# Two pairs of gated units ahead of the third scans, and key-value products formed head by head

## The edit

In each tile of stage one that has gated units behind it, VectorE forms two of the three pairs of units ahead of the third scans (point C) and one behind them; before it was one ahead and two behind. In stage two each product of 128 keys by 128 decayed values for a pair of heads becomes two products of 64 by 64, one for each head; the first writes partitions 0 to 63 of the bank, the second partitions 64 to 127, at the places that VectorE reads. The blocks off the diagonal are no longer formed.

```diff
--- before.py
+++ after.py
@@ -1341,11 +1341,11 @@
             if g == 1:
                 normalize_out(l, t)
             if behind(g):
-                hidden(*behind(g), 0)
+                for b in range(HIDDEN_BANKS - 1):
+                    hidden(*behind(g), b)
             scans((l, t, "C"))
             if behind(g):
-                for b in range(1, HIDDEN_BANKS):
-                    hidden(*behind(g), b)
+                hidden(*behind(g), HIDDEN_BANKS - 1)
             weigh_states((l, t, "B"))
             if g != 1:
                 normalize_out(l, t)
@@ -1836,8 +1836,10 @@
             for i in range(2):
                 bank = BK.claim(pe, ("u", t, i))
                 for j in range(4):
-                    pair = slice((4 * i + j) * P, (4 * i + j + 1) * P)
-                    last = mm(bank[:, j * P:(j + 1) * P], k[:, t, pair], vt[:, pair], True, True)
+                    for half in range(2):
+                        rows, at = slice(half * LD, (half + 1) * LD), j * P + half * LD
+                        head = slice((4 * i + j) * P + half * LD, (4 * i + j) * P + (half + 1) * LD)
+                        last = mm(bank[rows, at:at + LD], k[:, t, head], vt[:, head], True, True)
                 close(last)
 
         def scores(t):
```

## The computation

```python
x = L0_attn_x                                        # (8, 512, 256)
xn = layernorm(x)
x = x + ssm(xn) + local_attention_layers(xn)         # stage one
xn = layernorm(x)
x = x + linear_attention(xn) + routed_ffn(xn)        # stage two

# ssm: 16 states for each of 512 channels, a scan over the tokens
h = a_t * h + bx_t
y = einsum('bdn,bn->bd', h, c_t)

# each of two layers of local attention ends with gated units
h = h @ w1 + b1
a, g = split(h, 2)
h = a * gelu(g)
x = x + h @ w2 + b2

# linear_attention: 16 heads of 64, one 64x64 state for each head
o_t = einsum('bhd,bhde->bhe', q_t, state) * g_t
state = A * state + b_t * (k_t[:, None] * v_t[None, :])
```

## Baseline

| | |
|---|---|
| median of 3 runs | 428.6 us (428.52 to 428.9) |
| profiled execution | 427.42 us |
| span of its slowest core | 425.6 us (all cores 422.4 to 425.6) |
| mean granted TensorE clock | 0.98 to 0.996 |
| TensorE products busy | 395.3 us, 93% |
| VectorE busy | 290.7 us, 68% |
| ScalarE busy | 260.4 us, 61% |
| GpSimd busy | 237.6 us, 56% |
| chain that ended last | TensorE 65%, VectorE 20%, ScalarE 6% |

### Its profile

The page is one execution under the profiler, slowest core; times in us unless marked ns, Lnnn a source line. Parts: engine busy times, 40 slices in busy tenths (PEclk is TensorE's granted clock), DMA queues, the critical chain, the costliest instruction groups (busy, mean ns, idle before and its releaser), DMA issues.

```text
span 425.6 us, 6367 instructions; the slowest of 8 cores (422.4 to 425.6 us)
## 1 busy us (share of the span) xinstructions
PE 395.3 (93%) x2268; PEld 263.4 (62%) x2268; DVE 290.7 (68%) x492; ACT 260.4 (61%) x594; POOL 237.6 (56%) x133
## 2 busy tenths in 40 slices
PE   8989879779999989999998989999999999899997
PEld 4423445547758567775867877445444457687776
DVE  5653588798999999999998797901664036834641
ACT  1868566668788796887879686433373442724312
POOL 0183285885898999989899985400321014240520
PEclk9987989969999999999999999999999999999999
DMA  7620105314045340011539272000000000000000
GB/s 201 205 51 1 53 25 127 133 41 171 2 136 143 118 149 14 26 26 37 69 132 291 55 248 87 1 0 2 0 0 0 2 1 0 2 2 14 12 2 25
DMA packets 17117, 27.67 MB, mean 65 GB/s; under 512 B 1903, under 2 KB 11950, under 8 KB 17086
## 3 DMA queue, kind: packets, MB, share of 16 engines
q1 hardware_dynamic: 17086, 27.27, 21.8%
HBM read 25.66 MB, written 0.56 MB: 62 GB/s over the span
## 4 chain that ended last, share of the span: by engine, by line
PE 65%; DVE 20%; ACT 6%; issue 5%; POOL 1%; DMA 1%; SPq 0%; DVEq 0%; ACTq 0%; POOLq 0%
PE ps L1793 34%; PE ps L611 26%; DVE one_st L1245 9%; DVE one_y L1203 2%; PE ps L734 2%; ACT L250 2%; DVE one_st L1163 2%; PE ps L620 2%; DVE one_hid L1412 1%; ACT one_scratch L888 1%; PE ps L1801 1%; DMA one_xs<-one_xf 1%; ACT one_in_w L888 1%; DVE two_osq L2056 1%; DVE one_xf L1163 1%
## 5 line engine op out<-in xcount | busy, mean ns | idle before, releaser
L1498 POOL TENSOR_TENSOR one_st<-one_brow,one_xa 128x1024 f32<-128x1024 f32 x32 | 75.3, 2357 | 11.8 <-DMA one_brow<-rows_b 8.0
L1245 DVE TENSOR_TENSOR_SCAN one_st<-ps,one_st 128x512 f32<-128x512 f32 x64 | 74.5, 1205 | 1.6 <-ACT ps L888 1.6
L1513 POOL TENSOR_TENSOR one_y<-one_y,one_st 128x1024 f32<-128x1024 f32 x29 | 68.5, 2363 | 2.3 <-DVE one_st L1163 2.3
L611 PE MATMUL ps<-one_wqkv,one_hT 128*128 128x512 f32 x96 | 48.7, 634 | 1.4 <-ACT one_sm L888 1.4
L888 ACT ACTIVATE ps<-one_dt 128x512 f32<-128x512 f32 x64 | 37.3, 601 | 12.1 <-DVE one_st L1245 12.1
L611 PEld LDWEIGHTS ps<-one_hid,one_w 128*128 128x128 f32 (+1 forms) x352 | 40.0, 188 | 6.1 <-ACT one_hid L888 3.8
L611 PE MATMUL ps<-one_hid,one_w 128*128 128x128 f32 (+1 forms) x352 | 41.2, 276 | 2.1 <-ACT one_hid L888 0.9
L250 ACT ACT_TABLE_LOAD x26 | 33.4, 1283 | 5.2 <-PE ps L1793 3.9
L888 ACT ACTIVATE one_sm<-ps,one_nmax 128x256 f32<-128x256 f32 (+1 forms) x64 | 27.6, 456 | 12.6 <-DVE one_nmax L1321 12.6
L1163 DVE TENSOR_TENSOR one_st<-one_st,ps 128x1024 f32<-128x1024 f32 x29 | 35.1, 1214 | 0.3
L2212 POOL TENSOR_TENSOR two_ogg<-two_og,two_gate 128x512 f32<-128x512 f32 x8 | 11.9, 1496 | 38.1 <-DVE two_og L2056 38.1
(11 more groups left out here) (223 smaller groups left out, 850.1 us busy)
## 6 DMA issues: line engine op xcount, KB each, us to landing
one_brow<-rows_b SPq DMA_DIRECT2D x16, 256.0 KB, 3.8
one_wqkv<-in_L_ffn_wqkv SPq DMA_DIRECT2D x2, 1536.0 KB, 10.6
one_w<-in_ffn_w SPq DMA_DIRECT2D x2, 1364.0 KB
one_in_w<-in_L_attn_in_w SPq DMA_DIRECT2D x1, 1024.0 KB, 8.6
one_wo<-in_L_ffn_wo SPq DMA_DIRECT2D x2, 512.0 KB, 4.8
one_w<-in_L_ffn_w SPq DMA_DIRECT2D x2, 512.0 KB
two_wq<-in_L_attn_Wq SPq DMA_DIRECT2D x1, 1024.0 KB, 6.7
two_w1t<-in_W_turned SPq DMA_DIRECT2D x1, 1024.0 KB, 9.2
```

Of the source, the lines that this page charges most:

```text
L611: return pe.matmul(out, lhsT, rhs, start=first, stop=last)
L1245: nc.vector.tensor_tensor_scan(s, decay[:, i % 2, :], s, 0.0, ALU.mult, ALU.add).then_inc(scanned, 1)
L1498: nc.gpsimd.tensor_tensor(st[:, slot:slot + 2, :], row, xa[:, 2 * half:2 * half + 2, :], ALU.mult)\
L1513: nc.gpsimd.tensor_tensor(rows, rows, st[:, slot:slot + 2, :], ALU.add).then_inc(y_added, 1)
```

## Expected

TensorE and VectorE were taken to bound stage one by turns, TensorE alone stage two; 0.3 us plus 1.85 us gave 2.1 us, cut to 1.8 because no row showed weight loads keeping up: 426.8 us, range 425.9 to 429.2.

## On the chip

Change in run time: -0.37%.

The kernel takes 426.58 us after the change (median of 11 runs, 424.32 to 427.51) against 428.19 us before (11 runs); the ratio is 0.9963 with a 95% interval of 0.9945 to 0.998, a gain of 1.6 us. The profiled execution's spans are 420.4 to 422.5 us with a clock of 0.988 to 0.996; the eight spans of before have a median of 422.8 us, those of after 421.65. The single spans of the two pages (425.6 and 422.5 us) must not be set against each other: 1.7 of their 3.1 us lie ahead of the first place where the change acts, in the opening: the first gated units start at 106.28 us on the profiled core of before and at 104.54 on that of after, and at 102.19 on a second core of the execution of before.

A forecast was written before the change was run, and what follows sets the result against it.

The forecast's parts named there:

- Half the columns on halves that work side by side: Stage two: 32 instructions of 64 columns at 0.0275 us, 0.88 us a step, saving 0.86; three steps save 2.6 us.
- The strongest counter-case: Stage two: weight loads don't overlap, pitch stays 0.055 us, a step is 1.76 us, the kernel 429.1 us; no chance given.
- Changes of shape: Stage two: five new changes of product shape cost 0.15 us each and take 0.75 us back.
- the sum: Whole kernel: 1.85 us of stage two plus 0.3 us of stage one, 2.1 us gained, taken as 1.8.
- Stage one, the middle tiles: Five middle tiles: down products start some 0.7 us earlier, but wait for VectorE's addition before the output projection; nothing gained.
- Stage one, the last tile: Last tile, whose order differs: perhaps 0.4 us gained, less 0.1 us for waits of VectorE on the gates.
- The terms of stage two: Stage two: three shorter steps save 2.6 us, five changes of shape take 0.75 back, 1.85 us gained.
- the 0.3 us of stage one: Stage one in all: 0.4 us from the last tile less 0.1 us of VectorE's waits on gates.

## Looking back

### Why the prediction was right, and where its terms were not

The forecast of 426.8 us and of a faster kernel held (426.58 us, ratio 0.9963, interval 0.9945 to 0.998). **The main cause of the outcome is stage two.** Formed head by head, alternating between the two halves of the partitions (the half that a product writes to), the products of one state take 1.08 us of TensorE where they took 1.78 (1.88 for the third), and TensorE is the critical chain there. Net of what is given back this is 1.42 us from the first hidden products to the first products with the values: 24.42 us before, 23.00 us after, and also 23.00 us with the head-by-head products alone. The measured 1.6 us (0.9 to 2.4 by the interval) agree. With the reordered units alone the same stretch takes 24.43 us, and nothing in stage one is shorter.

- **Half the columns on halves that work side by side: right.** The forecast was that the 32 product instructions of 64 columns that form one state start every 0.0275 us, 0.88 us in all. The single records show pairs that start 0.0065 us apart, and a new pair every 0.0585 us: 0.029 us on average, 0.94 us in all, where the 16 instructions of whole products started every 0.112 us and took 1.79 us (0.109 and 1.74 in the forecast). That the two of a pair lie on different halves is argued from the order of the products: when it was changed, fewer started in pairs. The strongest counter-case, a pitch that stays at 0.055 us because weight loads don't overlap, did not come: 32 weight loads of 64 columns and 32 product instructions went through in 1.08 us. Both parts are needed. With all 128 columns on partition halves the products of a state took 1.89 us and the stretch 0.74 us more than before; with halved columns, but four products in a row on one half and then four on the other, they took 1.47 us. The Trainium skill (TensorE: Matmul & The Clock Gate, "The mechanism", under packing small matmuls) has products on different tiles of the array overlap and start about 4 ns apart, in a figure whose tiles differ in their rows. The two halves here differ in their output partitions, and their 0.0065 us agree with that in size.

- **Changes of shape: right, a little undersized.** Neighbouring products of another shape were forecast to cost 0.15 us at each of five new edges, 0.75 us. By the records the products alone save 3 x (1.79 - 0.94) = 2.55 us, and 1.71 us were left before the waits, so the five cost about 0.84 us, 0.17 each (an estimate from these numbers). They are seen as 0.1 us at each edge in the hidden products beside a state's products, and within the 1.08 us of these. The Trainium skill has the rule that changing the tiling mode drains the engine (TensorEngine Tiling (Array Packing), "Key Properties"). The trace agrees as far as each edge costs time; what the engine does in that time it does not show.

- **A wait that the sum did not have.** The forecast counted the products of the third state in full. But behind them VectorE adds the state and masks the scores, and this chain came only 0.51 us sooner where TensorE's products became 0.80 us shorter: TensorE waits 1.14 us for it, where it waited 0.85 us for ScalarE, and 0.29 us are lost.

- **Stage one, the middle tiles: right.** The forecast gave them nothing, since an earlier start of the down products would end in a wait for VectorE. The down products start some 0.7 us earlier, and the time turns into a wait of 0.77 us ahead of the output projection, for VectorE's addition. The distance from tile to tile stayed at 25.33 us, with the reordered units alone as well (25.34 us). When VectorE's addition was moved one place earlier in its order, that wait vanished and a tile still took 25.13 us: only 0.2 us were won, about what VectorE's idle time between its row maxima lost. That VectorE's order holds the rest of the tile is argued from this.

- **Stage one, the last tile: wrong.** The step that failed is the 0.4 us given to the last tile, "whose order differs", less 0.1 us of waits of VectorE for ScalarE's gates. Nothing of the 0.3 us came: 13.29 us from the last tile's units to the next in both kernels. Its output projection did start 0.35 us earlier against VectorE's units (5.97 us behind them, 6.32 before), but ScalarE, whose gates come next, makes its decays first, and those wait for VectorE's scans, which did not move. ScalarE over time, of after and then of before:

```profile
235.35 0.60 ACT L888 ACTIVATE ps<-one_dt 128x512 f32<-128x512 f32 x1 [1.96 <-DVE one_st L1245]
...
239.47 1.79 ACT L888 ACTIVATE one_in_w<-ps,one_col 128x128 f32<-128x128 f32 x6
```

```profile
237.09 0.60 ACT L888 ACTIVATE ps<-one_dt 128x512 f32<-128x512 f32 x1 [1.12 <-DVE one_st L1245]
...
241.20 1.79 ACT L888 ACTIVATE one_in_w<-ps,one_col 128x128 f32<-128x128 f32 x6
```

That the time came out within 0.2 us is in part luck. The sum was 2.1 us and was cut to 1.8 on no row; the traces have 1.42 us, all of it in stage two. The terms of stage two came to 1.85 us, and what they had too much, 0.14 us, and the wait of 0.29 us that they lacked make up the difference; the 0.3 us of stage one were wrong altogether. And the forecast started from 428.6 us, the median of three runs, while eleven runs of before have 428.19.

### What to carry to other kernels

Where only diagonal blocks of a product are used, form them alone, on partition halves, with the two halves alternating: two product instructions of 64 by 64 started every 0.058 us here where one whole instruction started every 0.11 us. But partition halves without fewer columns were a loss (0.74 us), and each change of shape took about 0.17 us back. Before an earlier start of one engine is counted, follow the engine that frees the buffers through the whole tile: VectorE had no idle time for 7 us, and 0.7 us of TensorE's wait only changed its place. The place to change was in VectorE's order: with its addition one place earlier as well, stage one became 0.9 us shorter by the trace (134.75 us where it was 135.66). And compare two traces by distances on one core, not by the spans of two slowest cores, whose 3.1 us of difference here lie more than half ahead of the first place where the change acts.

### What the runs showed that was not expected

With four products in a row on one half of the partitions and then four on the other, the two halves still meet in part: single records show 0.053 to 0.059 us between most neighbours, but three pairs that start together around each change of half (the first of them the fifth and the sixth record, though the first eight instructions in the program's order belong to one half), and 1.47 us for a state's products instead of the 1.9 us expected. How these pairs come about was not settled. And the edges of a stretch in another shape cost time on both sides: the twelve hidden products between the products of two states take 5.35 us from start to start (343.02 to 348.37) where they took 5.15 us (345.34 to 350.49).
